# The last layer of an eight-layer network: the order of its base and low-rank products, and of its closing normalization

### Which function is being tuned?

```python
def _L3_ffn_ref(x, gate_w, base_w, base_b, lora_A, lora_B):
    B, S, D_IN, D_OUT = (2, 256, 512, 512)
    E, K, R = (8, 2, 16)
    SCALING = 32.0 / 16.0
    gate_logits = jnp.einsum('bsd,ed->bse', x, gate_w)
    weights, selected = jax.lax.top_k(gate_logits, K)
    weights = jax.nn.softmax(weights.astype(jnp.float32), axis=2).astype(x.dtype)
    result = jnp.einsum('bsd,od->bso', x, base_w) + base_b
    w_full = jnp.sum(jax.nn.one_hot(selected, E, dtype=x.dtype) * weights[..., None], axis=2)
    low = jnp.einsum('bsd,erd->ebsr', x, lora_A)
    lora_out = jnp.einsum('ebsr,eor,bse->bso', low, lora_B, w_full)
    result = result + SCALING * lora_out
    return result
...
x = x + _layernorm(_L3_attn_ref(_layernorm(x, axis=-1), ...), axis=-1)
x = x + _layernorm(_L3_ffn_ref(_layernorm(x, axis=-1), L3_ffn_gate_w, L3_ffn_base_w, L3_ffn_base_b, L3_ffn_lora_A, L3_ffn_lora_B), axis=-1)
```

### What was edited?

On TensorE the base products of tiles 0 and 1 are issued before the transposes of the low-rank terms, and those of tile 2 right after them, before the wait for their copies. The low-rank products of these three tiles follow the wait; tiles 3 to 7 keep their order. On VectorE the statistics of a tile follow its eviction at once, not in pairs. The sums of a pair are made after the first tile of the next pair has been evicted (pair 0 after tile 2), instead of all at the end; those of the last pair come last. In the diff, `add_last` and `statistics_of` are new.

```diff
--- before.py
+++ after.py
@@ -174,6 +174,31 @@
         nc.vector.tensor_scalar(chip.prepared[:, n, 0, pair], chip.moments[:, n, pair, 0], -1.0, None,
                                 ALU.mult).then_inc(s_prepared, 1)
 
+    def statistics_of(self, dve, t):
+
+        chip, nc = self.chip, self.chip.nc
+        s_stats, s_prepared = chip.sem("ln_stats"), chip.sem("ln_prepared")
+        done = self.count("stats", (0, t // 2), 4) - 2 + 2 * (t % 2)
+        dve.wait_ge(self.rows[0], self.rows[1] + t + 1)
+        nc.vector.bn_stats(chip.stats[:, 0, t, :], self.src(t)).then_inc(s_stats, 1)
+        dve.wait_ge(s_stats, done - 1)
+        nc.vector.bn_aggr(chip.moments[:, 0, t, :], chip.stats[:, 0, t, :]).then_inc(s_stats, 1)
+        if t % 2:
+            dve.wait_ge(s_stats, done)
+            pair = slice(t - 1, t + 1)
+            nc.vector.tensor_scalar(chip.prepared[:, 0, 1, pair], chip.moments[:, 0, pair, 1], LN_EPS, None,
+                                    ALU.add).then_inc(s_prepared, 1)
+            nc.vector.tensor_scalar(chip.prepared[:, 0, 0, pair], chip.moments[:, 0, pair, 0], -1.0, None,
+                                    ALU.mult).then_inc(s_prepared, 1)
+
+    def add_last(self, dve, p):
+
+        chip, nc = self.chip, self.chip.nc
+        for t in (2 * p, 2 * p + 1):
+            self.wait_tile(dve, "scaled", t)
+            nc.vector.tensor_tensor(chip.x[:, t, :], chip.x[:, t, :], chip.f[:, t, :],
+                                    ALU.add).then_inc(chip.sem("ln_summed"), 1)
+
     def add_scaled(self, dve, p):
 
         chip, nc = self.chip, self.chip.nc
@@ -193,13 +218,7 @@
     def vector_end(self, dve):
 
         chip, nc = self.chip, self.chip.nc
-        if self.last:
-            for t in range(NT):
-                self.wait_tile(dve, "scaled", t)
-                nc.vector.tensor_tensor(chip.x[:, t, :], chip.x[:, t, :], chip.f[:, t, :],
-                                        ALU.add).then_inc(chip.sem("ln_summed"), 1)
-        else:
-            self.copy(dve, NT - 2, nc.vector.tensor_copy)
+        self.copy(dve, NT - 2, nc.vector.tensor_copy)
 
     def gpsimd(self, pool):
 
@@ -1098,20 +1117,32 @@
                         mm = nc.tensor.matmul(ps[:, t // 2, (t % 2) * 256:(t % 2) * 256 + N],
                                               yT[:, c, t * P:(t + 1) * P], ag[:, c, :], start=c == 0, stop=c == KC - 1)
                 mm.then_inc(s_low, 1)
+                banks = (6, 7, 0, 1, 2, 3, 4, 5)
+
+                def base(t):
+                    for c in range(KC):
+                        nc.tensor.matmul(ps[:, banks[t], :], yT[:, c, t * P:(t + 1) * P], w[:, c, :],
+                                         start=c == 0, stop=False)
+
+                def correction(t):
+                    nc.tensor.matmul(ps[:, banks[t], :], lowT[:, t * P:(t + 1) * P], b[:], start=False,
+                                     stop=True).then_inc(s_t, 1)
+
+                base(0)
+                base(1)
                 for t in range(NT):
                     pe.wait_ge(s_lw, t + 1)
                     mm = nc.tensor.transpose(ps[:, 4 + t // 4, (t % 4) * P:(t % 4 + 1) * P], low[:, t, :],
                                              chip.ident[:])
                     if t % 4 == 3:
                         mm.then_inc(s_t, 1)
-                for t in range(NT):
-                    if t == 0:
-                        pe.wait_ge(s_lT, 2)
-                    bank = (6, 7, 0, 1, 2, 3, 4, 5)[t]
-                    for c in range(KC):
-                        nc.tensor.matmul(ps[:, bank, :], yT[:, c, t * P:(t + 1) * P], w[:, c, :], start=c == 0, stop=False)
-                    nc.tensor.matmul(ps[:, bank, :], lowT[:, t * P:(t + 1) * P], b[:], start=False,
-                                     stop=True).then_inc(s_t, 1)
+                base(2)
+                pe.wait_ge(s_lT, 2)
+                for t in range(3):
+                    correction(t)
+                for t in range(3, NT):
+                    base(t)
+                    correction(t)
 
             @block.vector
             def _(dve):
@@ -1155,9 +1186,10 @@
                     dve.wait_ge(s_t, 2 + t + 1)
                     nc.vector.tensor_tensor(chip.f[:, t, :], ps[:, (6, 7, 0, 1, 2, 3, 4, 5)[t], :], bb[:],
                                             ALU.add).then_inc(s_f, 1)
-                    if t % 2:
-                        norms.vector(dve, t // 2)
-                norms.vector_end(dve)
+                    norms.statistics_of(dve, t)
+                    if t % 2 == 0 and t:
+                        norms.add_last(dve, t // 2 - 1)
+                norms.add_last(dve, NT // 2 - 1)
 
             @block.scalar
             def _(act):
```

### What did one profiled run look like?

One profiled execution on the slowest core, in us unless ns is written; L12 is line 12 of the kernel. 1 busy time (PEld: TensorE's weight loads), 2 busy tenths in 40 slices (PEclk: granted clock), 3 DMA queues, 4 the chain that ended last, 5 costly groups with the idle time before them and its releaser, 6 DMA issues. The chain is left out here.

```text
span 2396.8 us, 35809 instructions
## 1 busy us (share of the span) xinstructions
PE 2176.2 (91%) x13122; PEld 1351.4 (56%) x13122; DVE 1526.9 (64%) x2211; ACT 1307.3 (55%) x2192; POOL 643.5 (27%) x529
## 2 busy tenths in 40 slices
PE   6998999999999798999999977799999998999877
PEld 4666777777777585444444444334444445877453
DVE  3575777777777434589999935149999935333253
ACT  4464777766767421238888862118888873312321
POOL 1574666666666301230000011200000003500110
PEclk9998999999999899999999988899999999999888
DMA  5681111111111321150011001530211104000010
GB/s 139 212 259 44 49 57 57 49 62 49 64 50 49 105 88 46 32 133 21 22 29 34 2 1 71 139 81 2 54 28 35 21 14 150 1 1 1 0 32 35
DMA packets 82924, 138.78 MB, mean 58 GB/s; under 512 B 31201, under 2 KB 41185, under 8 KB 82802
## 3 DMA queue, kind: packets, MB, share of 16 engines
q1 hardware_dynamic: 82802, 137.11, 19.5%
HBM read 95.65 MB, written 41.03 MB: 57 GB/s over the span
## 5 line engine op out<-in xcount | busy, mean ns | idle before, releaser
L2580 POOL TENSOR_TENSOR l0a_p_low<-yT,l0a_p_high 128x1024 fp32r<-128x1024 f32 (+7 forms) x256 | 389.2, 1539 | 237.7 <-ACT l0a_p_high L2604 236.3
L212 POOL TENSOR_TENSOR applied<-prepared,neghalf 128x2 f32<-128x2 f32 x64 | 50.1, 783 | 1261.4 <-DVE prepared L174 1261.4
L1829 DVE TENSOR_REDUCE l2a_mx<-ps 128x2 f32<-128x1024 f32 x256 | 310.4, 1224 | 48.6 <-PE ps L1635 47.6
L1829 DVE TENSOR_REDUCE l1a_mx<-ps 128x2 f32<-128x1024 f32 x256 | 310.3, 1225 | 34.2 <-PE ps L1635 33.0
L1784 ACT ACTIVATE l1a_prob<-ps 128x512 f32<-128x512 f32 x512 | 278.3, 596 | 67.6 <-PE ps L1654 49.3
L1784 ACT ACTIVATE l2a_prob<-ps 128x512 f32<-128x512 f32 x512 | 278.3, 596 | 62.7 <-PE ps L1654 43.7
L2642 DVE TENSOR_REDUCE l0a_mx<-ps 128x1 f32<-128x512 f32 (+3 forms) x384 | 206.5, 552 | 76.0 <-PE ps L2485 55.0
L2657 DVE TENSOR_TENSOR yT<-ps,l0a_mrows 128x1024 f32<-128x1024 f32 (+7 forms) x256 | 193.1, 754 | 88.6 <-PE ps L2509 80.9
L2598 ACT ACTIVATE yT<-yT 128x1024 f32<-128x1024 f32 (+7 forms) x256 | 175.2, 684 | 116.8 <-DVE yT L2657 116.8
L2604 ACT CAST l0a_p_high<-yT 128x1024 fp32r<-128x1024 f32 (+7 forms) x256 | 172.5, 674 | 14.3
L2485 PE MATMUL ps<-l0a_k_high,l0a_q_high 128*128 128x512 f32 (+3 forms) x384 | 143.0, 387 | 35.4 <-DVE l0a_mx L2642 23.8
(11 more groups left out here) (330 smaller groups left out, 4141.7 us busy)
## 6 DMA issues: line engine op xcount, KB each, us to landing
l0a_q<-l0a_q SPq DMA_DIRECT2D x32, 512.0 KB, 3.2
l0q_woh<-in_l0a_wo SPq DMA_DIRECT2D x16, 512.0 KB, 5.2
l0a_q<-f SPq DMA_DIRECT2D x32, 256.0 KB, 4.7
l0a_q<-l0q_q_pe SPq DMA_DIRECT2D x32, 256.0 KB, 3.6
l0a_recip_rows<-l0a_recip_row SPq DMA_DIRECT2D x32, 256.0 KB, 3.5
l0a_o<-l0a_o_pair SPq DMA_DIRECT2D x16, 512.0 KB, 2.8
yT<-l0a_o SPq DMA_DIRECT2D x16, 512.0 KB, 3.3
l2a_k<-l2a_k_parts SPq DMA_DIRECT2D x16, 256.0 KB, 4.3
```

Of the source, the lines that this page charges most:

```text
L1829: nc.vector.tensor_reduce(mx[:, u % 2, :, p, t, c], banks(("pair", m)), AX.X, ALU.max).then_inc(s_red, 1)
L2580: nc.gpsimd.tensor_tensor(p_low[:, j % 4, P * j:T], prob[:, j % 4, P * j:T], p_high[:, j % 4, P * j:T], ALU.subtract).then_inc(s_pl, 1)
```

### How long did it take before?

| what | value |
|---|---|
| median of three runs | 2408.6 us |
| the profiled execution's own time | 2398.62 us |
| its span | 2396.8 us |
| mean granted TensorE clock | 0.962 |
| TensorE busy, share of the span | 91% |
| VectorE busy | 64% |
| ScalarE busy | 55% |
| GpSimd busy | 27% |

### Did it help?

The kernel now needs 0.5% less time.

The changed kernel took 2389.05 us, the median of 20 runs (2386.77 to 2399.21); the kernel before, run again beside it to 20 runs, 2402.2 us (2392.89 to 2408.64). The ratio is 0.995 with a 95% interval of 0.9941 to 0.9959, so 9.8 to 14.2 us less of 2402.2. The three times known before the prediction had their median at 2408.6; two of them are the two highest of the 20.

A forecast was written before the change was run, and what follows sets the result against it. TensorE was taken to set the time at the last layer's end. Its 7.8 us saving, 0.6 to 0.7 from statistics and perhaps 0.3 from transfers made about 8.8 us; forecast 2398.5 us, range 2391 to 2403.

The forecast's parts named there:

- main mechanism: End of the last layer: base products of two tiles and one tile fill TensorE's two idle gaps, with none added or removed.
- TensorE's term: Last layer's products: 4.0 + 0.8 + 2.5 + 0.5 = 7.8 us saved, with TensorE running unbroken at 2.4 GHz.
- The clock's share: First tile's base products: 5.93 us at the lower clock after the idle stretch, against 3.43 for others; 2.5 us saved.
- strongest way to end slower: Joined products: clock stays at 1.2 GHz over some 22 us, costing 11 us, about 2411 us; chance of any slower result 0.03.
- The tail's term: After the last eviction: ScalarE's last passes start 0.6 to 0.7 us sooner, last sum still waits; spread transfers may give 0.3.
- the earlier statistics: Tail: half of the last pair's 1.28 us statistics is done earlier, so ScalarE's last two passes start 0.6 to 0.7 us sooner.
- the spread transfers: Tail: the four output transfers, bunched after 2389.4 us before, spread out, which may give 0.3 us.
- The starting point: Whole kernel's time before: three times spread by 6.7 us, median at the top, on which the 2398.5 us forecast was based.

### Why the prediction missed its range, though its main mechanism held

**The main cause.** The kernel became faster mainly because TensorE, which sets the time of the last layer, no longer waits for VectorE's routing and no longer runs its first tile at the lower clock. Between the first narrow product and the last eviction it is 42.90 us instead of 51.27, and with the new order of the products alone, VectorE's part left as before, the same 42.90 us were measured, at a ratio of 0.9965 (0.9952 to 0.9979). The rest lies in the tail, 8.78 us instead of 10.97; with VectorE's part alone it was 8.81. Together 10.56 us, within the 9.8 to 14.2 us of the ratio 0.995.

**TensorE's term: right.** Forecast were 7.8 us: 4.0 and 0.8 of idle time, 2.5 of the slow first tile, 0.5 at the transposes. It came to 8.37. The difference is the transposes, put at about 1.4 us: with all inputs ready they took 0.88 us instead of 1.95, twice the saving.

**The clock's share: right.** The first tile's base products took 5.93 us at granted clocks of 0.50 (1.2 GHz) and then full, after 4.0 us without a product and eight transposes spread over 1.94 us. When the gap was filled with 3.43 us of discarded products and nothing else was changed, the granted clock stayed at 1.00 (2.4 GHz), the tile took 3.70 us and the stretch became 2.35 us shorter. The Trainium skill, "TensorE: Matmul & The Clock Gate", section "Why this matters for your kernels", advises against idle gaps between bursts of products; the trace agrees: the granted clock fell to 0.50 after the pause of 4.0 us and stayed at 1.00 with it filled. The forecast's strongest way to end slower, 1.2 GHz over the joined products for 11 us more, did not come: 1.00 from 2341.37 us to the last product.

**The tail's term: its path was read wrongly, and it came to twice the forecast.** The prediction gave it 0.6 to 0.7 us for the earlier statistics and 0.3 for the spread transfers, about 1.0 in all; it was 2.19. Its step was that the last sum waits for ScalarE's last two passes, and it put the removal of six sums from the tail at nothing. In the kernel before the last sum waited for VectorE itself: eight sums without a pause, 4.90 us, of which the seventh ended at 2392.41 us and ScalarE's last pass at 2392.22. The statistics brought 0.47 (tail 10.97 to 10.50 us when all sums were left at the end). Six sums less brought 1.15 up to the end of the last sum and 0.57 behind it. The 1.15 came in full because the second path became shorter with the first: GpSimd's three small operations between statistics and ScalarE had taken 1.07, 0.56 and 0.52 us beside VectorE's sums and took 0.69, 0.19 and 0.20 without them. Had they stayed slow, 0.07 of the 1.15 would be left, by an estimate from the same rows; with two of the three slowed again by discarded sums, the tail became 0.77 us longer. The rows were there to be read: the same three operations for the earlier pairs of the kernel before, with no sums beside them, took 0.70, 0.20 and 0.20 us.

**The starting point: most of the miss.** The forecast of 2398.5 us, with its saving of 8.8, starts from about 2407.3 us, near the median of three times. Over 20 runs the kernel before has 2402.2, so 5.1 us of the 9.45 between forecast and result are the starting point, the largest term that failed. Another 1.8 is the saving (10.56 for 8.8): 1.2 in the tail and 0.6 at the transposes. The last 2.6 is not in the last layer. From 2402.2 the same sum would have given 2393.4, inside the forecast's range. The prediction saw that the median stood at the top of its spread of 6.7 us, and moved only 1.3 us for it.

**Left open.** The medians lie 13.15 us apart and the last layer shows 10.56. The 2.6 us between them are within what the interval leaves: with identical code the last layer began anywhere between 2331.5 and 2341.6 us in the eight profiles. That start goes with the granted clock: the mean of the whole execution is 0.960 to 0.962 in the three profiles that began latest and 0.962 to 0.965 in the others. In 35 more executions of the kernel before, the 14 with a mean clock of at most 0.960 took 2404.6 us on average and the 11 with at least 0.963 took 2399.3. Why the clock differs between executions of one kernel stays open.

### What carries over to other kernels?

Where an in-order engine waits for a small chain on another engine, put ready work of it in the wait, just enough to cover it. Count its saving twice: the wait itself (6.02 us here with the faster transposes) and the clock that the wait had cost on the work behind it (2.35 us).

Look at what runs beside the small operations of a critical tail. Bulk work that looks free because its engine would be idle can lengthen them: here eight sums were the longest path of the tail and lengthened the second longest by 1.08 us. When two paths end within 0.1 us of each other, work out both before and after: shortening one alone brings next to nothing. Compare one such operation with its twins elsewhere in the same trace.

Work out the saving against the level that many runs would have, not against the median of three that are 6.7 us apart, and read a 0.5% effect from the stage that it lies in, not from the whole span.

### What did the runs show of the hardware?

A small GpSimd operation is slowed by a VectorE operation with two SBUF inputs. In the tail it was 0.70 to 1.07, 0.20 to 0.56 and 0.20 to 0.53 us, so 0.33 to 0.37 us each, and the first and the second of the three operations show it in all five profiles with such VectorE sums beside them (before, the new order of the products alone, the filled gap, the sums at the end, the extra sums). The likeness of the three is no fixed price: each began 0.16 to 0.22 us after one of the sums, which start 0.60 us apart. In the earlier layers of the kernel before, the same first operation took 1.13 to 1.20 us at eleven places, each time beside two VectorE operations that read two tiles in SBUF. Two of these places:

```profile
2138.82 1.41 DVE L182 SCALAR_TENSOR_TENSOR x<-f,applied,x 128x512 f32<-128x512 f32 x2
2138.99 1.14 POOL L212 TENSOR_TENSOR applied<-prepared,neghalf 128x2 f32<-128x2 f32 x1 [7.10 <-DVE prepared L174]
...
2317.15 1.41 DVE L182 SCALAR_TENSOR_TENSOR x<-f,applied,x 128x512 f32<-128x512 f32 x2
2317.25 1.20 POOL L212 TENSOR_TENSOR applied<-prepared,neghalf 128x2 f32<-128x2 f32 x1 [1.77 <-DVE prepared L174]
```

Here it began 0.17 and 0.10 us after VectorE's pair and ended 1.31 and 1.30 us after it. At all eleven places the later start (0.16 or 0.17 us) goes with 1.13 or 1.14 us and the earlier (0.10) with 1.20. A GpSimd operation that waits until the VectorE operation in progress is over would show just this. The delay would then depend on how much of VectorE's operation is left; in this trace it was 0.33 to 0.50 us. This is read from the rows alone, and no run was made to test it.

VectorE's sums did not suffer: they began 0.60 us apart in the tail of the kernel before, with GpSimd working beside them up to 2390.66 us and without it after. Copies out of PSUM of the same length slowed nothing. Nor did an addition with one PSUM and one SBUF input, beside which the same first operation took 0.70 us in the kernel after:

```profile
2356.78 0.68 DVE L1187 TENSOR_TENSOR f<-ps,l3f_bb 128x512 f32<-128x512 f32 x1
2356.88 0.70 POOL L231 TENSOR_TENSOR applied<-prepared,neghalf 128x2 f32<-128x2 f32 x1 [27.56 <-DVE prepared L191]
```

The Trainium skill, "GPSIMD Engine Reference", section "Specifications", says that GpSimd shares its SBUF interfaces with VectorE and contends with VectorE instructions that have two SBUF inputs. The runs agree for two SBUF inputs, with 0.33 to 0.50 us for one small operation beside them.

The start of a layer that no change had touched moved by 10 us over eight profiles, as much as the whole effect, and was latest in the profiles with the lower mean granted clock.
